# Windowed attention and GLU kernel: V as the stationary operand in column halves, the rotary tables applied before the root, and a new order of the groups in a slot

## The chip, the cores and the metric

The kernel runs on one core of one Trainium2 chip. The metric is the device time of one execution in microseconds (us), the median of several runs. The core's engines are TensorE (PE; its weight loads are shown apart as PEld), VectorE (DVE), ScalarE (ACT), GpSimd (POOL) and SyncE (SP). They run side by side and wait for one another through semaphores; the instructions of one engine run in the order in which they are written.

## The reference

The input is 16 sequences of 128 tokens of width 256. A matrix-LSTM cell between `x` and a context is added first; it is not changed here. Then come six layers of an attention and a feed-forward block:

```python
q = l2norm(q) * qs; k = l2norm(k) * ksc            # 16 heads of 64
q = q * cos * scale + rotate_half(q) * sin * scale
k = k * cos * inv + rotate_half(k) * sin * inv
sim = einsum('bhwie,bhwje->bhwij', bq, bk2) * 8     # window of 64 and the one before
attn = softmax(where(mask, -max, sim), -1)
out = einsum('bhwij,bhwje->bhwie', attn, bv2)
x = out @ Wo + x
x = (a * gelu(gate)) @ W2 + b2 + x                  # after a LayerNorm and W1
```

Both blocks read their input with half of the channels shifted by one token. Everything is float32. With 128 tokens the two windows of a sequence are one banded 128x128 matrix of scores per head.

## The kernel before

After the cell (`m_sweep`) comes `sweep`, which calls `body(n)` on every engine. A body is a pair of sequences in one layer: 8 pairs times 6 layers are 48 bodies, and two more that empty the pipeline. A body has 8 slots, `k` = 0 to 7: a slot is one group of 4 heads of one sequence, 384 slots in all (`s = 8n + k`). The order of work is written out by hand, engine by engine. The attention of one group is spread over several slots. TensorE's part of slot `s` before:

- QK (L351): q and k of group `s` into the PSUM bank `bQK`, six matmuls of 512 columns; ACT squares them (L616), DVE sums them per head and applies a floor (L770, L774), POOL takes the power -1/2 (L1061), DVE multiplies `bQK` by it (L817). DVE multiplies by the first rotary table (L821), POOL by the second in four pieces (L1070), and POOL adds the two (L1077).
- pT (L370): the exponentials of group `s-3` transposed, four matmuls; ACT copies them to SBUF (`PTs`, L633).
- sims (L379): the scores of group `s-2`, 4 matmuls with 64 rows each, the two halves of the rows in turn; DVE adds the band (L791), takes the maximum (L793) and subtracts it (L811), and ACT takes the exponential (L664).
- V (L398): six matmuls of 256 columns into `bV`, copied by ACT into `V65`, in which each head has a 65th column of ones.
- PV (L407): group `s-3`, the transposed probabilities stationary, `V65` moving: 65 columns per head, the 65th being the sum of the softmax. DVE divides by it (L800, L804).
- one piece of the feed-forward block: W1 (L471) in five slots and half a piece in a sixth, W2 (L456) in k = 4 and 5; the output projection Wo (L440) in k = 3 and 7.
- O (L478): PV's result transposed back, two matmuls; ACT copies it to `OTs` (L627).
- TR (L486): the rotated q and k of group `s-1` transposed, four matmuls; DVE copies them (L865) for sims.

A float32 matmul is shown as two PE instructions, so the four matmuls of PV are x8 in the trace; transposes and the split (`F32R`) QK and V matmuls are one each. `residual`, `final_add`, the LayerNorm (`bn_stats`) and the split of the next layer's weights (L884, in the first 38 bodies of the sweep) are DVE's work besides. `bQK`, `bTR`, `bPT`, `bPVO` and `bY` are one bank each, so each is free only when its reader is done. One array, `arena`, holds most SBUF buffers; its name stands for many of them in the rows.

## Time and profile before

| | before |
|---|---|
| median of 3 runs | 3445.32 us (3437.2 to 3448.37) |
| the profiled execution's own time | 3447.22 us |
| its span | 3445.5 us |
| TensorE busy | 3327.5 us (97%), weight loads 2835.5 us (82%) |
| VectorE busy | 2697.4 us (78%) |
| GpSimd busy | 2199.9 us (64%) |
| ScalarE busy | 1636.5 us (47%) |
| chain that ended last | PE 73%, DVE 12%, issue 8%, ACT 5% |

Busy shares are means over the span. Matmuls overlap in time, so how long a group of them holds TensorE is read from the start of one group to the start of the next, not from durations. The chain is the work followed back from the last instruction, at each step to what released it. The granted TensorE clock has a mean of 0.967 and is 1.00, the 2.4 GHz level, in the stretches used below.

### The profile page before, as it was taken

How to read it: one execution, taken by the hardware profiler on the slowest of the kernel's cores; microseconds unless marked ns; L12 is line 12 of the kernel's file. 1: busy time of each engine (PE TensorE's matmuls, PEld its weight loads, DVE VectorE, ACT ScalarE, POOL GpSimd, SP SyncE). 2: the span in 40 equal slices, each digit the busy share in tenths (PEclk: the TensorE clock that was granted, in tenths of full speed). 3: DMA queues.
4: the chain of work that ended last, by engine and by line, in shares of the span. 5: the costliest groups of instructions: out<-in, count | busy, mean ns of one | idle time of the engine just before them, and what ended most of it. 6: DMA issues, size and time to landing. Idle time of an engine off the chain costs nothing.

```text
span 3445.5 us, 70077 instructions
## 1 busy us (share of the span) xinstructions
PE 3327.5 (97%) x21202; PEld 2835.5 (82%) x21202; DVE 2697.4 (78%) x5847; ACT 1636.5 (47%) x3052; POOL 2199.9 (64%) x2727
## 2 busy tenths in 40 slices
PE   7996999999999999999999999999999999999997
PEld 6985788888888888888888888888888888888885
DVE  4657788888888888888888888888888887887884
ACT  3442444544544544544544454455445444444542
POOL 2326766666666667666667666667666667666661
PEclk8558999999999999999999999999999999999999
DMA  4113000002100002100003100003100002000000
GB/s 147 41 41 115 15 14 27 14 33 102 36 14 28 14 33 102 35 15 27 14 20 109 41 15 24 17 14 110 45 14 23 14 1 86 26 0 0 0 0 25
DMA packets 37323, 124.99 MB, mean 36 GB/s; under 512 B 5392, under 2 KB 13200, under 8 KB 36368
## 3 DMA queue, kind: packets, MB, share of 16 engines
q10 hardware_dynamic: 13824, 56.63, 4.5%
q0 software_dynamic: 6528, 37.75, 3.2%
q1 hardware_dynamic: 16784, 28.36, 2.6%
q8 instruction: 88, 1.44, 0.2%
q14 instruction: 99, 0.81, 0.1%
HBM read 82.88 MB, written 39.85 MB: 36 GB/s over the span
## 4 chain that ended last, share of the span: by engine, by line
PE 73%; DVE 12%; issue 8%; ACT 5%; DVEq 1%; POOL 0%; DMA 0%; ACTq 0%; SPq 0%; POOLq 0%
PE bY L471 11%; PE bQK L351 11%; PE bV L440 10%; PE bPVO L407 9%; PE bV L398 8%; PE bSIM L379 6%; PE bV L456 4%; PE bPT L370 3%; PE bTR L486 3%; DVE arena L817 2%; ACT L674 2%; PE bSIM L523 2%; DVE arena L811 2%; PE bPVO L478 1%; DVE arena L865 1%
## 5 line engine op out<-in xcount | busy, mean ns | idle before, releaser
L1070 POOL TENSOR_TENSOR arena<-arena,tabB 128x128 f32<-128x128 f32 x1536 | 855.6, 586 | 603.1 <-DVE arena L817 600.5
L1061 POOL TENSOR_TENSOR rq<-ss,neghalf 128x8 f32<-128x8 f32 x384 | 631.9, 1646 | 336.0 <-DVE ss L774 320.4
L351 PE MATMUL bQK<-Wqkv,xT 128*128 128x512 f32 x2304 | 637.4, 412 | 26.0 <-DVE arena L817 18.8
L616 ACT ACTIVATE arena<-bQK 128x512 f32<-128x512 f32 x384 | 229.3, 597 | 798.6 <-PE bQK L351 797.5
L471 PE MATMUL bY<-zT,W 128*128 128x256 f32 x2112 | 513.7, 384 | 5.9 <-DVE hT L876 3.9
L1077 POOL TENSOR_TENSOR arena<-arena 128x512 f32<-128x512 f32 x384 | 492.2, 1282 | 33.6 <-POOL arena L1070 7.0
L351 PEld LDWEIGHTS bQK<-Wqkv,xT 128*128 128x128 f32 x2304 | 405.8, 189 | 118.0 <-DVE arena L817 20.7
L770 DVE TENSOR_REDUCE ss_raw<-arena 128x8 f32<-128x512 f32 x384 | 262.1, 683 | 243.0 <-ACT arena L616 239.4
L471 PEld LDWEIGHTS bY<-zT,W 128*128 128x128 f32 x2112 | 386.4, 190 | 52.6 <-issue 8.1
L664 ACT ACTIVATE arena<-arena 128x512 f32<-128x512 f32 x384 | 242.1, 631 | 373.6 <-DVE arena L811 370.6
L407 PE MATMUL bPVO<-V,PTs 128*128 128x65 f32 x3072 | 393.4, 271 | 5.3 <-ACT PTs L633 2.0
L407 PEld LDWEIGHTS bPVO<-V,PTs 128*128 128x128 f32 x3072 | 374.1, 191 | 15.8 <-ACT PTs L633 15.0
L398 PE MATMUL bV<-Wqkv,xT 128*128 128x256 f32 x2304 | 374.5, 298 | 0.0
L865 DVE COPY arena<-bTR 128x512 f32<-128x512 f32 x384 | 262.5, 684 | 129.0 <-PE bTR L486 128.9
L440 PE MATMUL bV<-Wo,arena 128*128 128x256 f32 x1536 | 347.5, 379 | 1.2 <-ACT arena L627 1.2
L398 PEld LDWEIGHTS bV<-Wqkv,xT 128*128 128x128 f32 x2304 | 295.8, 189 | 46.6
L440 PEld LDWEIGHTS bV<-Wo,arena 128*128 128x128 f32 x1536 | 284.3, 190 | 36.2 <-ACT arena L627 1.5
L379 PE MATMUL bSIM<-arena 64*128 64x128 f32 x3072 | 274.7, 297 | 25.7 <-DVE arena L865 25.7
L456 PE MATMUL bV<-W,hT 128*128 128x256 f32 (+1 forms) x1152 | 285.2, 389 | 1.9 <-DVE y L756 1.1
L821 DVE TENSOR_TENSOR arena<-arena,tabA 128x512 f32<-128x512 f32 x384 | 267.8, 697 | 18.4 <-DVE arena L817 2.2
L379 PEld LDWEIGHTS bSIM<-arena 64*128 64x128 f32 x3072 | 201.2, 186 | 93.6 <-issue 56.0
L793 DVE TENSOR_REDUCE mx<-arena 128x4 f32<-128x512 f32 x384 | 263.4, 686 | 13.2
(137 smaller groups left out, 5382.9 us busy)
## 6 DMA issues: line engine op xcount, KB each, us to landing
split_dram<-unit_split ACTq DMA_DIRECT2D x48, 768.0 KB, 3.3
Wqkv<-split_dram POOLq DMA_DIRECT2D x24, 1536.0 KB, 6.8
unit<-in_wqkv_dram ACTq DMA_DIRECT2D x48, 384.0 KB, 3.1
W<-in_w_dram SPq DMA_DIRECT2D x30, 256.0 KB, 2.8
Wo<-in_wo_dram SPq DMA_DIRECT2D x6, 1024.0 KB, 4.8
W<-in_w_dram SPq DMA_DIRECT2D x6, 768.0 KB, 4.3
out_dram<-y SPq DMA_DIRECT2D x4, 512.0 KB, 3.6
x<-in_x_dram SPq DMA_DIRECT2D x1, 1792.0 KB, 12.4
```

What stands on the lines that cost most here:

```text
L351: last = mm(bQK[:], xT[second][:, a, c, :], Wqkv[:, g * KC + c, w, 0:2 * GF], start=t == 0, stop=t == len(terms) - 1)
L379: last = mm(bSIM[:, h % 2, (h // 2) * P:(h // 2 + 1) * P], qkT[k % 2][r0:r0 + DH, h // 2, :], qkT[k % 2][r0:r0 + DH, 2 + h // 2, :], start ...
L398: last = mm(bV[:, 0:GF], xT[second][:, a, c, :], Wqkv[:, g * KC + c, w, 2 * GF:QKV], start=t == 0, stop=t == len(terms) - 1)
L407: last = mm(bPVO[:, h * 65:h * 65 + 65], PTs[(k + 1) % 2][:, (h % 2) * 2 + h // 2, :], V65[(k + 1) % 4][:, h, :], start=True, stop=True)
L440: last = mm(bV[:, 0:D], OTs[:, c, :], Wo[:, c, :], start=c == 0, stop=c == OC - 1)
L456: last = mm(bV[:, 0:D], hT[0:fsize[c], c, (k - 4) * P:(k - 3) * P], W2[0:fsize[c], c, :], start=c == 0, stop=c == FC - 1)
L471: last = mm(bY[:, a * TOK:(a + 1) * TOK], W1[:, 2 * chunk + gate, c, :], zT[:, c, :], start=c == 0, stop=c == KC - 1)
L821: V.tensor_tensor(u1[:].rearrange("p (a h d) -> p a h d", a=2, h=HG), qn[:].rearrange("p (a h d) -> p a h d", a=2, h=HG), tabA[:].unsqueez ...
L865: V.tensor_copy(qkT[(k + 1) % 2][:].rearrange("p c t -> p (c t)"), bTR[:]).then_inc(qkt_ready, 1)
L1061: T(rq[:], ss[:], neghalf[:], ALU.pow).then_inc(rq_ready, 1)
L1070: last = T(dst[:, :, lo:lo + DH // 2], src[:, :, hi:hi + DH // 2], tabB[:, a:a + 1, lo:lo + DH // 2].broadcast_to([P, HG, DH // 2]), ALU.mult)
L1077: T(u[k % 2][:], u1[:], u2[:], ALU.add).then_inc(u_ready, 1)
```

## The change

TensorE's order in a slot becomes PV (now of group `s-4`), sims (`s-2`), QK (`s`), V (`s`), pT (`s-3`), TR (`s-1`), W1, Wo, W2, and then the small transposes. In PV, V is stationary (64 columns per head) and the transposed probabilities move (128 columns per head); the result of the heads h = 0, 2 goes to the lower 64 partitions of `bPVO` and that of 1, 3 to the upper. It comes out in the layout that Wo needs, so O (L478) and L804 are gone. `OTs` has two buffers.

The softmax: DVE adds the band and takes the negated maximum; ACT takes one exponential per head with that as its bias and with `accum_out` for the sum; DVE takes the reciprocal of the sums, and POOL multiplies the exponentials by it (`pn`) before they are transposed.

The rotary part: DVE multiplies the raw `bQK` by both tables (`u1`, `u2`), POOL adds (`ua`) and then multiplies by the root `rq`. The tables are built once a layer, not once a pair. The feed-forward pieces move by a slot: W1 stands in k = 7 and 0 to 4, W2 in k = 5 and 6.

The core of the diff:

```diff
-                        for h in range(HG):
-                            last = mm(bPVO[:, h * 65:h * 65 + 65], PTs[(k + 1) % 2][:, (h % 2) * 2 + h // 2, :], V65[(k + 1) % 4][:, h, :],
-                                      start=True, stop=True)
-                        last.then_inc(pv_done, 1)
+                        for h in range(HG):
+                            r0 = DH * (h % 2)
+                            last = mm(bPVO[r0:r0 + DH, (h // 2) * P:(h // 2 + 1) * P], Vs[k % 4][:, h, :],
+                                      PTs[k % 2][:, (h % 2) * 2 + h // 2, :], start=True, stop=True)
+                        last.then_inc(pv_done, 1)
...
                     if live(s, TS):
+                        pe.wait_ge(xts_ready, 2 * n + second + 1)
+                        pe.wait_ge(xlo_ready, 2 * n + second + 1)
...
+                            pe.wait_ge(u12_ready, s)
...
+                        pe.wait_ge(pn_ready, i + 1)
...
-                    i = s - 3
-                    if live(i, TS):
-                        pe.wait_ge(on_ready, i + 1)
-                        for j in range(2):
-                            last = nc.tensor.transpose(bPVO[:, j * P:(j + 1) * P], O[(k + 1) % 2][:, j * P:(j + 1) * P], ident)
-                        last.then_inc(ot_done, 1)
...
-                        fn(pr[k % 2][:], sc[k % 2][:], ACT.Exp).then_inc(exp_ready, 1)
+                        for h in range(HG):
+                            last = fn(pr[k % 2][:, h, :], masked[k % 2][:, h, :], ACT.Exp, bias=nmx[k % 2][:, h:h + 1],
+                                      accum_out=psums[k % 2][:, h:h + 1])
+                        last.then_inc(exp_ready, 1)
...
-                        V.tensor_tensor(sc[k % 2][:], masked[:], mx[:].unsqueeze(2).broadcast_to([P, HG, P]),
-                                        ALU.subtract).then_inc(sub_ready, 1)
...
-                        V.tensor_tensor(qn[:].rearrange("p (h d) -> p h d", d=DH), bQK[:].rearrange("p (h d) -> p h d", d=DH),
-                                        rq[:].unsqueeze(2).broadcast_to([P, 2 * HG, DH]), ALU.mult).then_inc(qn_ready, 1)
...
+                        V.tensor_tensor(u2[:].rearrange("p (g z d) -> p g z d", z=2, d=DH // 2),
+                                        bQK[:].rearrange("p (g z d) -> p g z d", z=2, d=DH // 2)[:, :, ::-1, :],
+                                        tabB[:].rearrange("p g (z d) -> p g z d", z=2), ALU.mult).then_inc(u12_ready, 1)
...
+                        T(pn[(k + 1) % 2][:], pr[(k + 1) % 2][:], rec[(k + 1) % 2][:].unsqueeze(2).broadcast_to([P, HG, P]), ALU.mult).then_inc(pn_ready, 1)
...
+                        T(ua[:], u1[:], u2[:], ALU.add).then_inc(ua_ready, 1)
...
+                        T(u[k % 2][:].rearrange("p (h d) -> p h d", d=DH), ua[:].rearrange("p (h d) -> p h d", d=DH),
+                          rq[:].unsqueeze(2).broadcast_to([P, 2 * HG, DH]), ALU.mult).then_inc(u_ready, 1)
```

TensorE, one slot of W1 in the loop over bodies, before (`arena` is `pr`, `qkT` or `u`, `V_2` one of the four buffers `V65`, `W` the weights W1):

```order
L351 MATMUL bQK<-Wqkv,xT 128x512 x6
L370 MATMUL bPT<-pack,arena 128x128 x4
L379 MATMUL bSIM<-arena 128x128 x4
L398 MATMUL bV<-Wqkv,xT 128x256 x6
L407 MATMUL bPVO<-V_2,PTs 128x65 x4
L466 ISA
L471 MATMUL bY<-zT,W 128x256 x4
L478 MATMUL bPVO<-pack,O 128x128 x2
L486 MATMUL bTR<-pack,arena 128x128 x4
```

and the same kind of slot after the change:

```order
L353 MATMUL bPVO<-PTs,Vs 64x128 x4
L363 MATMUL bSIM<-arena 128x128 x4
L371 REGISTER_ALU
L373 MATMUL bQK<-Wqkv,xT 128x512 x6
L391 MATMUL bV<-Wqkv,xT 128x256 x6
L410 MATMUL bPT<-pack,arena 128x128 x4
L418 MATMUL bTR<-pack,arena 128x128 x4
L427 REGISTER_ALU
L432 MATMUL bY<-zT,W 128x256 x4
```

PV moved to the front, with a 64x128 output where it was 128x65, and stands beside sims; the two O transposes are gone; TR moved ahead of W1.

GpSimd, two slots before (the root, four pieces of the second table, the sum):

```order
L1061 TENSOR_TENSOR rq<-ss,neghalf 128x8
L1070 TENSOR_TENSOR arena<-arena,tabB 128x4x32 x4
L1077 TENSOR_TENSOR arena<-arena 128x512
L1061 TENSOR_TENSOR rq<-ss,neghalf 128x8
L1070 TENSOR_TENSOR arena<-arena,tabB 128x4x32 x4
L1077 TENSOR_TENSOR arena<-arena 128x512
```

and after (L1047 is `pn` of group `s-3`, L1056 the root, L1059 `ua`, L1064 the product with the root):

```order
L1047 TENSOR_TENSOR arena<-arena,rec 128x512
L1056 TENSOR_TENSOR rq<-ss,neghalf 128x8
L1059 TENSOR_TENSOR arena<-arena 128x512
L1064 TENSOR_TENSOR arena<-arena,rq 128x512
L1047 TENSOR_TENSOR arena<-arena,rec 128x512
L1056 TENSOR_TENSOR rq<-ss,neghalf 128x8
L1059 TENSOR_TENSOR arena<-arena 128x512
L1064 TENSOR_TENSOR arena<-arena,rq 128x512
```

The four pieces went to DVE as one instruction; two instructions over 512 columns came in, and the one of the softmax stands behind the root and the product of the slot before.

## Rows read from the trace of the kernel before

**Rows 1.** Busy time by engine in one body: us of PE, PEld, DVE, ACT, POOL.

```profile
1764.60:1829.40 64.80, 63.95 (x420) 54.38 (x418) 53.08 (x110) 32.12 (x60) 45.74 (x57) 1.00 0.26 89
```

**Rows 2.** Timeline of PE, one W1 slot: start us, us, group.

```profile
1829.36 1.65 PE L351 MATMUL bQK<-Wqkv,xT 128*128 128x512 f32 x6
1830.85 0.60 PE L370 MATMUL bPT<-pack,arena 128*128 128x128 f32 x4
1831.38 0.71 PE L379 MATMUL bSIM<-arena 64*128 64x128 f32 x8
1832.02 0.97 PE L398 MATMUL bV<-Wqkv,xT 128*128 128x256 f32 x6
1832.83 1.00 PE L407 MATMUL bPVO<-V,PTs 128*128 128x65 f32 x8
1833.67 1.95 PE L471 MATMUL bY<-zT,W 128*128 128x256 f32 x8
1835.45 0.38 PE L478 MATMUL bPVO<-pack,O 128*128 128x128 f32 x2
1835.67 0.60 PE L486 MATMUL bTR<-pack,arena 128*128 128x128 f32 x4
1836.03 1.65 PE L351 MATMUL bQK<-Wqkv,xT 128*128 128x512 f32 x6
```

**Rows 3.** Timeline of PE: Wo and W2, and Wo a body later.

```profile
1823.60 3.62 PE L440 MATMUL bV<-Wo,arena 128*128 128x256 f32 x16
1827.06 1.89 PE L471 MATMUL bY<-zT,W 128*128 128x256 f32 x8
...
1864.17 2.95 PE L456 MATMUL bV<-W,hT 128*128 128x256 f32 x12
1867.05 0.44 PE L478 MATMUL bPVO<-pack,O 128*128 128x128 f32 x2
...
1888.32 3.62 PE L440 MATMUL bV<-Wo,arena 128*128 128x256 f32 x16
```

**Rows 4.** Timeline of PE: the same Wo in two bodies of the last layer.

```profile
2923.97 3.62 PE L440 MATMUL bV<-Wo,arena 128*128 128x256 f32 x16
...
2988.10 3.62 PE L440 MATMUL bV<-Wo,arena 128*128 128x256 f32 x16
```

**Rows 5.** Timeline of the other engines in the slot of rows 2.

```profile
1831.05 0.60 ACT L616 ACTIVATE arena<-bQK 128x512 f32<-128x512 f32 x1 [4.76 <-PE bQK L351]
...
1831.67 0.69 DVE L770 TENSOR_REDUCE ss_raw<-arena 128x8 f32<-128x512 f32 x1 [0.56 <-ACT arena L616]
...
1832.39 0.17 DVE L774 TENSOR_SCALAR ss<-ss_raw 128x8 f32<-128x8 f32 x1
...
1832.64 1.66 POOL L1061 TENSOR_TENSOR rq<-ss,neghalf 128x8 f32<-128x8 f32 x1 [1.16 <-DVE ss L774]
...
1835.20 0.68 DVE L817 TENSOR_TENSOR arena<-bQK,rq 128x512 f32<-128x512 f32 x1
...
1836.11 2.16 POOL L1070 TENSOR_TENSOR arena<-arena,tabB 128x128 f32<-128x128 f32 x4 [1.80 <-DVE arena L817]
...
1838.43 1.28 POOL L1077 TENSOR_TENSOR arena<-arena 128x512 f32<-128x512 f32 x1 [0.16 <-POOL arena L1070]
```

**Rows 6.** Single lines: instructions, durations ns as least, median, most.

```profile
L1070 POOL TENSOR_TENSOR arena<-arena,tabB x1536: 440/456/1170, 288.7 to 3376.5; 128x128 f32<-128x128 f32 x192
...
L1113 POOL TENSOR_TENSOR arena<-arena,pack x32: 1038/1039/1041, 17.1 to 232.3; 128x512 f32<-128x512 f32 x32
...
L884 DVE TENSOR_TENSOR unit_split<-unit,unit_split x38: 1026/1965/1972, 323.4 to 2721.8; 128x768 fp32r<-128x768 f32 x38
```

**Rows 7.** Groups by line: count, busy us, mean ns.

```profile
L664 ACT ACTIVATE arena<-arena 128x512 f32<-128x512 f32 x384 | 242.1, 631 | 373.6 <-DVE arena L811 370.6
...
L582 ACT ACTIVATE xT<-bPT 128x128 fp32r<-128x128 f32 x97 | 26.9, 277 | 96.3 <-PE bPT L336 96.3
...
L471 PEld LDWEIGHTS bY<-zT,W 128*128 128x128 f32 x2112 | 386.4, 190 | 52.6 <-issue 8.1
```

More of the change, by code:

```diff
@@ L461, in body @@
+                    m, c1 = (n - 1, 0) if k == 7 else (n - 2, k + 1)
+                    if k not in (5, 6) and live(m, NT):
                         if c1 == 0:
@@ new lines, in body @@
+                    if k in (3, 7) and live(G, 2 * NT):
+                        pe.wait_ge(ots_ready, 4 * G + 4)
+                        pe.wait_ge(wo_in, 16 * (G // NB + 1))
+                        if live(s, TS):
+                            pe.wait_ge(v_ready, s + 1)
+                        elif due(G):
+                            pe.wait_ge(y1_ready, G)
+                        for c in range(OC):
+                            last = mm(bV[:, 0:D], OTs[1 if k == 3 else 0][:, c, :], Wo[:, c, :], start=c == 0, stop=c == OC - 1)
+                        last.then_inc(wo_done, 1)
@@ new lines, in body @@
+                    if k in (1, 5):
+                        G = 2 * n + (1 if k == 1 else 2)
+                        if live(G, 2 * NT + 1):
+                            transpose_y(G, 1 if k == 1 else 0, s)
+                    if k == 4 and live(n - 1, NT):
+                        if due(2 * n):
+                            pe.wait_ge(y1_ready, 2 * n)
+                        if live(s - 3, TS):
+                            pe.wait_ge(pts_ready, s - 2)
+                        for b in range(2):
+                            bi = (2 * (n - 1) + b) % NB
+                            last = mm(bPT[:, b * P:(b + 1) * P], shift, y[:, bi, P:D], start=True, stop=True)
+                        last.then_inc(sh_done, 1)
@@ new lines, in body @@
+                    if k == 6 and live(n - 1, NT):
+                        if due(n):
+                            pe.wait_ge(xn_ready, n)
+                        if live(s - 3, TS):
+                            pe.wait_ge(pts_ready, s - 2)
+                        for c in range(KC):
+                            for b in range(2):
+                                last = nc.tensor.transpose(bPT[:, (2 * c + b) * P:(2 * c + b + 1) * P],
+                                                           xn[:, b, c * P:(c + 1) * P], ident)
+                        last.then_inc(zt_done, 1)
@@ new lines, in body @@
+                    m, c1 = n - 2, k
+                    if k in (0, 2, 4) and live(m, NT):
+                        lm = m // NPAIR
+                        act.wait_ge(w1_done, FC * m + c1 + 1)
+                        for a in range(2):
+                            chunk = c1 + a
+                            f = fsize[chunk]
+                            p0 = GATE_ROW if chunk == FC - 1 else 0
+                            last = fn(gel[a][0:f, :], bY[p0:p0 + f, a * TOK:(a + 1) * TOK], ACT.Gelu,
+                                      bias=b1_col[p0:p0 + f, lm, 1, chunk:chunk + 1])
+                        last.then_inc(gelu_ready, 1)
```

449 lines of the change are left out of this document (190 added, 259 removed).

## Prediction

> **What bounds the kernel now.** I looked first at the busy time in one body of the steady part: of 64.8 us TensorE is busy 63.95, VectorE 53.1, GpSimd 45.7 and ScalarE 32.1 [rows 1]. So TensorE sets the pace and only what shortens its own queue, or makes it wait, counts. I then read TensorE's timeline from start to start [rows 2]: QK 1.49, pT 0.53, sims 0.64, V 0.81, PV 0.84, W1 1.78, O 0.22, TR 0.36, together 6.67 us. Without W1 a slot holds TensorE for 4.89 us. Wo adds 3.46 and W2 2.88 [rows 3]. A body is then 8 x 4.89 = 39.1, W1 5.5 x 1.78 = 9.8, Wo 6.9, W2 5.8, and 16 small instructions (input transposes, shift, z transposes) at about 0.1 each, 1.5: 63.1 us. It takes 64.72 from one Wo to the same Wo a body later [rows 3], and 64.13 in the last layer, where L884 is gone [rows 4]. So only 1.6 us a body, 1.0 at the end, are waits. The 48 bodies are some 3090 of the 3445 us; the cell and the ends I leave as they are.
>
> **TensorE's own work.** Two things go and one is dearer.
> - O is gone: 0.22 us a slot [rows 2].
> - PV before: eight pieces at 0.105. Only 65 columns stream in a piece, while each transpose streams 128 columns in 0.11 (O, two in 0.22), so a piece is set by its load of 128 stationary columns, not by the stream. After, each piece streams 128 columns: 8 x 0.107 = 0.86 if one follows the other, half of it, 0.43, if the two column halves run together.
> - Do they? The trace shows it for rows: sims are eight pieces of 128 columns, of alternating row halves, and take 0.64 together with the changes of mode around them; eight in line would be 0.86 without these. So halves of the array do run together. No row shows it for columns.
> - The change of mode costs something: pT is 0.53 from its start to the first of sims, where four transposes are 4 x 0.11 = 0.44, so 0.09 goes to entering; and V, right behind sims, is 0.81. Sims' own 0.64 is 0.43 plus 0.1 after the first pair and 0.1 on leaving. V's six pieces without a change I take as 0.70, an estimate: W1's eight double-pass pieces of 256 columns are 0.22 each, so 0.11 for the stream of a single pass, and the first gap is the stretched one. So one change is 0.2. Before there are two in a slot (into sims and out), after three (into PV, to sims, out).
>
> The slot after: entering 0.09, PV 0.64 (like sims), sims 0.64, QK 1.59 (now the one with the stretched first gap), V 0.70, pT 0.44, TR 0.40: 4.50 us. Against 4.89 that saves 0.39 a slot, 3.1 a body. Bounds for this term: with the columns in line PV is 0.86 + 0.2 = 1.06, the slot is 4.92, and nothing is saved (-0.03 a slot); if column halves need no change of mode it saves 0.6. I take 0.39, because sims is the nearest row. TensorE's own work in a body becomes 63.1 - 3.1 = 60.0.
>
> The Trainium skill ("TensorE: Matmul & The Clock Gate", "Part 3: Packing small matmuls", What overlaps and what doesn't) says that a weight load overlaps with a running matmul only when the row group differs. Both column halves have the same rows. In full mode this trace disagrees: W1's pieces, all of the same rows, follow at 0.22 [rows 2] with loads of 0.19 beside them [rows 7]. Whether it holds among column halves no row shows; it is a rival below.
>
> **VectorE and ScalarE.** VectorE loses L811, L817 and L804 (half as many columns) and gains the second table: with L817's 0.68 for 512 columns [rows 5] and half of it for L804 that is 0.68 x 2 + 0.34 - 0.68, 1.0 us a slot or 8 of the 53 in a body [rows 1]. That is no time by itself; it hides the added reciprocal. ScalarE's one exponential of 0.63 [rows 7] becomes four of 128 columns; the nearest is the copy L582 with 0.28 [rows 7], and the sums are not shown anywhere. Bounds: 0.6 (no more than now) and 2.2 (four at twice L582). I take 1.3. In a slot the exponential may start at about 3.5 us behind QK's start, or 4.7 with a table load, ends by 6.0, and its reader on POOL is due at 7.6. It stays hidden unless it takes over 2.9.
>
> **GpSimd's chain, the new wait.** Before, POOL's work on group `s` was wanted only at TR. Now TensorE's pT in slot `s+1` waits for `pn` of group `s-2`, which stands behind the root, `ua` and the product of slot `s` in POOL's queue; behind pT on TensorE stand TR, W1 and the whole next slot. From QK's start, by [rows 5]: the root starts after 1832.64 - 1829.36 = 3.28, plus 0.1 for the stretched QK, 3.4; it ends at 5.05. Both table products on DVE are ready by 4.7. `ua` like L1077 1.28, to 6.35; a gap of 0.16 (as before L1077); the product x; 0.1; `pn` x. Done at 6.65 + 2x. TensorE wants it at slot + QK + V. In a W1 slot that is 4.50 + 1.78 + 1.59 + 0.70 = 8.57.
> What x is no row shows exactly. L1113, 512 columns with a broadcast operand, is 1.04; L1077 with two full operands is 1.28; the pieces of L1070 are 0.44 for 128 columns, 1.76 for 512 if the cost went by piece [rows 6]. I take 1.15, between the two of the right size, and keep 1.04 and 1.76 as ends. Then pn is done at 8.95 and pT waits 0.4.
> W1 slots come in a row at k = 0, 1, 2; a wait in one gives the next POOL time, so two of three pay: 0.8. At k = 2 the chain W1, gelu, input transposes, ACT, L761's two subtractions stands ahead of the reciprocal on DVE and makes pn late by 0.4 (my estimate). The short slot k = 4 (half of W1, shift: 4.50 + 0.9 + 0.4 = 5.8) pays 0.8.
>
> **VectorE at k = 5 to 7.** The LayerNorm statistics (about 1.7) and L884 now stand together with `final_add`, the input's lower half and `xn`. L884 takes 1.97 where POOL is at work and 1.03 where it isn't [rows 6]. Followed in order, sims at k = 7 finds `qkT` 0.8 late, and the root at k = 6 starts so late that pT at k = 7 waits 0.4. Waits in a body: 0.8 + 0.4 + 0.8 + 0.8 + 0.4 = 3.2, against 1.6 now. Without L884 1.2 of this goes: 2.0.
> At x = 1.04 the sum of waits is about 2.4, at x = 1.28 4.2, at x = 1.76 8.
>
> **The sum.** With L884: 60.0 + 3.2 = 63.2, against 64.7 is -1.5. In the last ten bodies 60.0 + 2.0 = 62.0 against 64.1 is -2.1. The first two bodies, which have no feed-forward work to hide behind, I count at nothing. 36 x 1.5 + 10 x 2.1 = 75 us. The profiled execution took 3447.2, so 3372; the median is 1.9 below it: 3370. Tables once a layer, the dropped column of ones and the two `OTs` buffers cost nothing: they sit on POOL and ACT beside TensorE.
>
> **Rivals.**
> - A, the forecast: column halves together, waits of 2.4 to 4.2. 46 bodies of 62.4 to 64.2: 3340 to 3425. In each case something is left.
> - B, TensorE runs through: column halves together, waits of 1 or less, because the POOL products are near 1.04, the sums on ACT are cheap and VectorE has 8 us less. 46 x (64.6 - 61.0) = 166: 3280, and 3235 if there are no waits at all and less for the mode. For it: VectorE's slack. Against it: pn stands where POOL reaches it last.
> - C, the column halves run in line: own work 63.3, slots longer by 0.4, so waits of only about 1: 64.3, -0.3 a body: 3430. For it: no row shows columns together.
> - D, slower: GpSimd becomes the bound. With x = 1.76 `pn` is done at 10.2, pT waits 1.6 in two of three W1 slots and 2.2 at k = 4; waits of 8 and a body of 68.0: + 3.4 x 46 = 155: 3500. It decides from x = 1.33, where the waits eat the 3.1 and the 1.6. For it: the pieces of L1070, also broadcast; against it, L1113.
> - E, slower: loads don't overlap among column halves. A load of 64 columns is half of the 0.105 above, so a piece is 0.05 + 0.107 and PV 8 x 0.16 + 0.2 = 1.5, the slot 5.35: own work 66.8, waits 1, + 3.2 x 46 = 147: 3490. This is the skill's rule above, taken at its word.
>
> **How the numbers follow.** A 0.52, B 0.23, C 0.10, D 0.09, E 0.03, and 0.03 for a slower start or end. The time is A's, 3370, its own range 3340 to 3425. For 8 in 10 I take most of B in and C's edge: 3265 to 3435. A measurement of this kernel tells a change from none at about 0.3%, 10 us. Faster by over that: A, B and half of C, 0.81; the same: half of C and a little of D's near end, 0.07; slower 0.12.
>
> **What would show it.** From start to start in the new timeline: PV to sims 0.6 (A, B), 1.1 (C) or 1.5 (E); QK 1.6 and V 0.7 behind it; the POOL products of 512 columns at 1.04 to 1.28; waits of PE for POOL at pT in k = 1, 3 and 5, and for DVE at k = 6 and 7; the body at 63.2, in the last layer 62.0. The prediction is wrong in its mechanism if PV takes over 0.9, if TensorE's waits are mostly for ScalarE, or if a POOL product is over 1.33.

## The result

| | us, median | runs |
|---|---|---|
| before | 3441.39 | 4 (3437.2 to 3448.37) |
| after | 3248.11 | 4 (3245.57 to 3251.04) |
| ratio | 0.9437 | 95% interval 0.9416 to 0.9457 |

The change saves 193 us, 5.6%. The forecast was 3370 with a range of 3265 to 3435: the direction is right, and the time lies 17 us below the range. The profiled execution took 3251.04 us with a span of 3249.3, against 3447.2 and 3445.5 before. In the steady part the granted clock is full in both, so times there compare directly.

Of the 196.2 us by which the span is shorter, counted from QK's start to QK's start:

| stretch | before | after | saved |
|---|---|---|---|
| start to the first QK of the loop | 281.75 | 277.27 | 4.5 |
| first two bodies | 119.4 | 107.9 | 11.5 |
| 45 further bodies, up to the last body's QK | 2913.3 (64.74 each) | 2737.6 (60.84 each) | 175.6 |
| last body's QK to the end | 131.1 | 126.5 | 4.6 |

The 4.5 us of the first row are not the change's: up to the loop both kernels do the same work, and in the runs below this stretch takes 265 to 282 us whichever of the two they start from (265 in e8, 282 in e13).

### The profile page after: what moved, and what is told of

It is laid out like the page before. It is cut to its first block, busy times and chain, and to the rows that moved or that the text cites. A ratio compares the mean times of both kernels' runs of the same rounds, so it can differ in the third digit from the quotient of the medians.

```text
span 3249.3 us, 68248 instructions
## 1 busy us (share of the span) xinstructions
PE 3118.8 (96%) x20434; PEld 2570.5 (79%) x20434; DVE 2203.3 (68%) x5075; ACT 2053.5 (63%) x5738; POOL 2103.4 (65%) x1833
## 4 chain that ended last, share of the span: by engine, by line
PE 72%; POOL 13%; issue 6%; DVE 5%; ACT 2%; DMA 1%; DVEq 0%; POOLq 0%; SPq 0%; ACTq 0%
PE bQK L373 14%; PE bY L432 11%; PE bV L444 10%; PE bSIM L363 6%; PE bV L460 6%; PE bPVO L353 5%; PE bPT L410 4%; PE bV L391 4%; PE bTR L418 4%; POOL rq L1056 4%; POOL arena L1047 3%; POOL arena L1059 3%; DVE ss_raw L817 2%; ACT arena L655 2%; POOL arena L1064 2%
## 5 line engine op out<-in xcount | busy, mean ns | idle before, releaser
L1056 POOL TENSOR_TENSOR rq<-ss,neghalf 128x8 f32<-128x8 f32 x384 | 630.5, 1642 | 579.7 <-DVE ss L821 579.1
L672 ACT ACTIVATE arena<-arena,nmx 128x128 f32<-128x128 f32 x1536 | 594.6, 390 | 1.7
L1047 POOL TENSOR_TENSOR arena<-arena,rec 128x512 f32<-128x512 f32 x384 | 399.4, 1040 | 287.9 <-DVE rec L793 287.6
L1059 POOL TENSOR_TENSOR arena<-arena 128x512 f32<-128x512 f32 x384 | 485.4, 1264 | 0.0
L1064 POOL TENSOR_TENSOR arena<-arena,rq 128x512 f32<-128x512 f32 x384 | 403.4, 1051 | 33.6 <-POOL arena L1059 6.8
L817 DVE TENSOR_REDUCE ss_raw<-arena 128x8 f32<-128x512 f32 x384 | 262.6, 684 | 177.3 <-ACT arena L655 171.7
L391 PEld LDWEIGHTS bV<-Wqkv,xT 128*128 128x128 f32 x2304 | 325.0, 189 | 35.2
L391 PE MATMUL bV<-Wqkv,xT 128*128 128x256 f32 x2304 | 333.2, 280 | 0.0
L665 ACT ACTIVATE PTs<-bPT 128x512 f32<-128x512 f32 x384 | 229.3, 597 | 121.2 <-PE bPT L410 106.9
L800 DVE TENSOR_TENSOR arena<-bSIM,pack 128x512 f32<-128x512 f32 x384 | 260.5, 678 | 64.5 <-PE bSIM L363 63.0
L410 PE MATMUL bPT<-pack,arena 128*128 128x128 f32 x1536 | 240.4, 279 | 60.3 <-POOL arena L1047 59.9
L672 ACT ACTIVATION_READ_ACCUMULATOR arena<-arena,nmx 128x1 f32 x1536 | 289.9, 189 | 0.0
L747 DVE TENSOR_TENSOR y<-y,bV 128x256 f32 (+1 forms) x96 | 40.5, 421 | 348.1 <-PE bV L444 348.1
```

Of the source, the lines that this page charges most:

```text
L391: last = mm(bV[:, 0:GF], xT[second][:, a, c, :], Wqkv[:, g * KC + c, w, 2 * GF:QKV], start=t == 0, stop=t == len(terms) - 1)
L410: last = nc.tensor.transpose(bPT[:, h * P:(h + 1) * P], pn[(k + 1) % 2][:, h, :], ident)
L672: last = fn(pr[k % 2][:, h, :], masked[k % 2][:, h, :], ACT.Exp, bias=nmx[k % 2][:, h:h + 1], accum_out=psums[k % 2][:, h:h + 1])
L1047: T(pn[(k + 1) % 2][:], pr[(k + 1) % 2][:], rec[(k + 1) % 2][:].unsqueeze(2).broadcast_to([P, HG, P]), ALU.mult).then_inc(pn_ready, 1)
L1056: T(rq[:], ss[:], neghalf[:], ALU.pow).then_inc(rq_ready, 1)
L1059: T(ua[:], u1[:], u2[:], ALU.add).then_inc(ua_ready, 1)
```

## The profile after

Share of the engines in the whole span, and the chain that ended last, by engine:

```profile
PE 3118.8 (96%) x20434; PEld 2570.5 (79%) x20434; DVE 2203.3 (68%) x5075; ACT 2053.5 (63%) x5738; POOL 2103.4 (65%) x1833
...
PE 72%; POOL 13%; issue 6%; DVE 5%; ACT 2%; DMA 1%; DVEq 0%; POOLq 0%; SPq 0%; ACTq 0%
```

TensorE is still the engine that sets the end. VectorE fell from 78% to 68%, ScalarE rose from 47% to 63%. The window from one body's V at `k` = 2 to the next one's answers to [rows 1]; the numbers behind the engines are busy us and, in brackets, instructions, then the clock (1.00), DMA share and GB/s:

```profile
1801.29:1862.17 60.88, 58.69 (x397) 48.09 (x396) 42.54 (x94) 39.95 (x113) 41.31 (x35) 1.00 0.15 50
```

A body is 60.88 instead of 64.7 us (60.34 instead of 64.13 in the last layer). TensorE has 5.3 us less work in it, by busy time, and 2.2 us idle.

TensorE's timeline in a slot with W1, as [rows 2]; first number the start, second the length with its modelled end:

```profile
1849.06 1.66 PE L373 MATMUL bQK<-Wqkv,xT 128*128 128x512 f32 x6
...
1850.56 0.87 PE L391 MATMUL bV<-Wqkv,xT 128*128 128x256 f32 x6
...
1851.27 0.60 PE L410 MATMUL bPT<-pack,arena 128*128 128x128 f32 x4
...
1851.70 0.60 PE L418 MATMUL bTR<-pack,arena 128*128 128x128 f32 x4
...
1852.14 1.89 PE L432 MATMUL bY<-zT,W 128*128 128x256 f32 x8
...
1853.96 0.66 PE L353 MATMUL bPVO<-PTs,Vs 128*64 128x128 f32 x8
...
1854.55 0.71 PE L363 MATMUL bSIM<-arena 64*128 64x128 f32 x8
...
1855.19 1.66 PE L373 MATMUL bQK<-Wqkv,xT 128*128 128x512 f32 x6
```

From start to start: QK 1.50, V 0.71, pT 0.43, TR 0.44, W1 1.82, PV 0.59, sims 0.64: a slot of 6.13 us, 0.54 less than [rows 2]. Length of each slot, from QK's start to the next QK's start, as the median of bodies 10 to 30:

| k | 0 | 1 | 2 | 3 | 4 | 5 | 6 | 7 | body |
|---|---|---|---|---|---|---|---|---|---|
| before | 6.66 | 6.83 | 6.74 | 9.78 | 8.31 | 8.86 | 7.16 | 10.38 | 64.74 |
| after | 6.13 | 6.51 | 6.97 | 9.59 | 5.72 | 8.05 | 8.30 | 9.59 | 60.88 |

(W2 moves from k = 4, 5 to k = 5, 6, so single columns are not compared.) Waits are left only at pT: V to pT takes 0.71 without a wait, and 0.81, 1.48, 1.14 and 1.17 at k = 1, 2, 5 and 6, together 1.8 us a body. Read in the same way, the waits of a body before are 1.8 us too: 0.7 at QK (0.15, 0.06 and 0.49 at k = 1, 2 and 6), 0.6 at sims of k = 5, and the rest around PV at k = 3 and 7. So the 3.9 us that a body lost are all TensorE's own work, from about 63 to 59.1; the change moved the waits and left their sum. The largest, at k = 2, in the merged timeline of TensorE, VectorE and GpSimd, with the idle time before a row in brackets:

```profile
1801.02 0.29 DVE L758 TENSOR_TENSOR xT<-bPT,xT 128x128 fp32r<-128x128 f32 x1 [2.72 <-ACT xT L582]
...
1801.29 0.86 PE L391 MATMUL bV<-Wqkv,xT 128*128 128x256 f32 x6
...
1801.43 0.17 DVE L793 RECIPROCAL rec<-psums 128x4 f32<-128x4 f32 x1
...
1801.67 1.04 POOL L1047 TENSOR_TENSOR arena<-arena,rec 128x512 f32<-128x512 f32 x1 [1.08 <-DVE rec L793]
...
1802.77 0.66 PE L410 MATMUL bPT<-pack,arena 128*128 128x128 f32 x4 [0.62 <-POOL arena L1047]
```

The input transposes (copied by ScalarE, L582) hold up VectorE's subtractions for the input's lower half (L758), these the reciprocal, it GpSimd's division product, and it pT. In the groups by line (busy us, mean ns, idle us before them):

```profile
L1056 POOL TENSOR_TENSOR rq<-ss,neghalf 128x8 f32<-128x8 f32 x384 | 630.5, 1642 | 579.7 <-DVE ss L821 579.1
...
L672 ACT ACTIVATE arena<-arena,nmx 128x128 f32<-128x128 f32 x1536 | 594.6, 390 | 1.7
L1047 POOL TENSOR_TENSOR arena<-arena,rec 128x512 f32<-128x512 f32 x384 | 399.4, 1040 | 287.9 <-DVE rec L793 287.6
...
L1059 POOL TENSOR_TENSOR arena<-arena 128x512 f32<-128x512 f32 x384 | 485.4, 1264 | 0.0
L1064 POOL TENSOR_TENSOR arena<-arena,rq 128x512 f32<-128x512 f32 x384 | 403.4, 1051 | 33.6 <-POOL arena L1059 6.8
...
L672 ACT ACTIVATION_READ_ACCUMULATOR arena<-arena,nmx 128x1 f32 x1536 | 289.9, 189 | 0.0
```

The product x of the prediction is 1.04 to 1.05, the low end. An exponential is two instructions, 0.39 and a read of the sum with 0.19.

## A second limit that was in the kernel before

TensorE's own work in a W1 slot fell by 0.54 us. Why could the slot follow? Before, QK of the next slot had to wait until `bQK` was read by L817, the product with the root. In [rows 2, 5]: QK starts at 1829.36, the root is done at 1834.30, L817 starts at 1835.20 and ends at 1835.88, the next QK starts at 1836.03. VectorE did not wait for the root in those 0.9 us. It was busy with what stands ahead of L817 in its order of work, the softmax and the division:

```profile
1832.58 0.69 DVE L791 TENSOR_TENSOR arena<-bSIM,pack 128x512 f32<-128x512 f32 x1
...
1833.31 0.69 DVE L793 TENSOR_REDUCE mx<-arena 128x4 f32<-128x512 f32 x1
...
1833.96 0.18 DVE L800 RECIPROCAL rec<-bPVO 128x4 f32<-128x4 f32 x1
1834.26 0.42 DVE L804 TENSOR_TENSOR O<-bPVO,rec 128x256 f32<-128x256 f32 x1
1834.60 0.68 DVE L811 TENSOR_TENSOR arena<-arena,mx 128x512 f32<-128x512 f32 x1
```

In the whole run VectorE waited for the root ahead of L817 only 7 times, 5.2 us together:

```profile
  POOL rq L1061: 5.2, 7
```

So the bank `bQK` has a circle of its own: written by QK, squared, summed, then VectorE's queue, then L817, then the next QK. In the medians L817 ends 6.52, 6.78, 6.69 and 7.10 us behind QK's start at k = 0, 1, 2 and 6, four of the slots with W1, and QK follows 0.06 us later at k = 1, 2 and 6. TensorE's own work in such a slot is 6.67. The two limits were about equal, and a faster TensorE alone would have run into the other.

After, band and maximum stand ahead of the sum, division and subtraction are gone from VectorE, and both table products read `bQK` right behind the floor, without the root. The merged timeline of ScalarE, VectorE and GpSimd in the slot shown in the section before:

```profile
1850.76 0.60 ACT L655 ACTIVATE arena<-bQK 128x512 f32<-128x512 f32 x1 [1.75 <-PE bQK L373]
...
1851.39 0.69 DVE L817 TENSOR_REDUCE ss_raw<-arena 128x8 f32<-128x512 f32 x1 [0.71 <-ACT arena L655]
...
1852.27 0.69 DVE L825 TENSOR_TENSOR arena<-bQK,tabA 128x512 f32<-128x512 f32 x1
1852.36 1.64 POOL L1056 TENSOR_TENSOR rq<-ss,neghalf 128x8 f32<-128x8 f32 x1 [3.28 <-DVE ss L821]
...
1852.88 0.68 DVE L827 TENSOR_TENSOR arena<-bQK,tabB 128x512 f32<-128x512 f32 x1
...
1853.98 1.27 POOL L1059 TENSOR_TENSOR arena<-arena 128x512 f32<-128x512 f32 x1
...
1855.40 1.04 POOL L1064 TENSOR_TENSOR arena<-arena,rq 128x512 f32<-128x512 f32 x1 [0.16 <-POOL arena L1059]
```

The bank is free at 1853.56, 4.50 us behind QK's start, and QK comes at 6.13: 1.6 us of room. The experiments test this, the two lanes of PV, and the waits at pT. Ratios are to the kernel before, measured beside each run; its median was 3434 to 3441 us, so differences of a few us between runs say nothing.

## Experiments: the parts alone

**e2_before_no_O**: the kernel before without its transposes of O.

```diff
-  for j in range(2): nc.tensor.transpose(bPVO[:, j*P:(j+1)*P], O[...], ident)   # TensorE, ot_done
-  act.wait_ge(ot_done, i + 1)
+  act.wait_ge(on_ready, i + 1)
```

> The kernel before without the two O transposes (it leaves out the transposition of the attention's result). Theory 1: 0.22 us in each of 384 slots, -84 us on 3441, or 3357. Rival (waits): the wait for the division on VectorE goes too and the gain is over 110 us, or the freed time turns into waits and it is under 50.

Measured 3422.87, ratio 0.9946 (0.9926 to 0.9966): 18 us for 0.22 us of TensorE in each of 384 slots, 84. The body is 64.21. What ate the rest, by TensorE's waits (us in total, times, longest) and timeline:

```profile
PE bQK L351 <- DVE arena L809: 54.2, 50, 3.1
```
```profile
1831.63 0.60 PE L480 MATMUL bTR<-pack,arena 128*128 128x128 f32 x4
1832.34 1.65 PE L351 MATMUL bQK<-Wqkv,xT 128*128 128x512 f32 x6
```

TR to QK takes 0.71 here, against 0.36 in [rows 2]: QK waits for the product that frees the bank (L809). The W1 slots at k = 1, 2 and 6 did not get shorter at all: 6.92, 6.74 and 7.38 against 6.83, 6.74 and 7.16. The second limit is real, and the rival (under 50 us) holds, not theory 1.

**e3_before_pv_cols**: e2, and V stationary in column halves.

```diff
-  mm(bPVO[:, h*65:h*65+65], PTs[...][:, (h%2)*2+h//2, :], V65[...][:, h, :])
+  mm(bPVO[DH*(h%2):..., (h//2)*P:(h//2+1)*P], V65[...][:, h, 0:DH], PTs[...][:, (h%2)*2+h//2, :])
```

> The kernel before in its old order, without the O transposes and with V stationary in column halves (it leaves out the transposition and takes no sum of the softmax). Theory 1: PV from start to start goes from 0.84 to about 0.67 us, a change of mode in and out included, so -65 us more than without the O transposes alone: about 3292. Rival (each change of mode costs as much as the overlap gains, and the new order is what pays): within 15 us of the run without the O transposes.

Measured 3372.87, ratio 0.98 (0.9768 to 0.9831), body 63.58. PV falls from 0.84 to 0.59; V, now between sims and another change of mode, is 0.89 instead of 0.81. Both expectations missed (3292, or within 15 us of e2). TR to QK now exceeds 0.36 by 0.10, 0.55, 0.39 and 1.15 at k = 0, 1, 2 and 6: over the 45 bodies the excess is 93 us, against 33 in the kernel before. VectorE waited for the root ahead of the product (here L810) 5.2 us in all, as before. So without O and with the column halves, in the old order, the gain is about 70 us. TensorE's own work in a W1 slot is 6.33 here, against 6.67 before and 6.13 after: the last 0.2 comes from the new order, with PV and sims side by side and V behind QK.

**e4_before_rotary**: the kernel before with only the new rotary part.

```diff
-  dve.wait_ge(rq_ready, s + 1)
-  V.tensor_tensor(qn, bQK, rq, mult);  V.tensor_tensor(u1, qn, tabA, mult)
+  V.tensor_tensor(u1, bQK, tabA, mult);  V.tensor_tensor(u2, bQK_swapped, tabB, mult)
-  T(rq, pow); 4 x T(u2, qn, tabB, mult); T(u, u1, u2, add)              # GpSimd
+  T(rq, pow); T(ua, u1, u2, add); T(u, ua, rq, mult)
```

> The kernel before with the rotary part of the changed one: raw q and k times both tables on VectorE, the root last on GpSimd. Theory 1: TensorE's own work is the same, so the steady bodies stay at 64.7 less at most 0.3 us; only the first two bodies, where nothing hides the chain, gain some 5 us each: 3420 to 3441. Rival (waits): the earlier release of the bank of QK takes most of the 1.6 us of waits a body away: -50 us or more.

Measured 3463.86, ratio 1.0068 (1.0047 to 1.0088): 0.7% slower, and both expectations missed. (Its tables are still built once a pair, in the larger form, 0.8 us more of GpSimd's time a body.) In the old order on VectorE both products stand behind the division and the subtraction. At k = 0, 1 and 2 the root is done 1.3 to 1.5 us before the second of them starts, and that one ends 6.96 to 7.12 us behind QK's start, later than L817 did, and the slots are 7.17, 7.02 and 7.02:

```profile
PE bQK L351 <- DVE arena L819: 48.0, 99, 2.2
```

Taking the root out of the bank's circle gains nothing where VectorE's queue is what makes the circle long. One part gives -70, the other +22, and the whole, with the new order and the four exponentials, -193. The parts are no sum.

**e13_root_first**: the kernel after, with the rotary part as it was.

```diff
-  V.tensor_tensor(u1, bQK, tabA); V.tensor_tensor(u2, bQK_swapped, tabB)
+  dve.wait_ge(rq_ready, s + 1)
+  V.tensor_tensor(qn, bQK, rq); V.tensor_tensor(u1, qn, tabA)
   # GpSimd: 4 x T(u2, qn, tabB), T(u, u1, u2, add) behind the root
```

> The changed kernel in its new order, with only the rotary part as before: root first, product with it on VectorE, first table on VectorE, second table in four pieces on GpSimd. Theory 3 (before, QK's bank is released 6.6 us behind QK's start because VectorE's product waits for the root and stands behind the division and the subtraction; the new order needs a release within 6.1): here the release is at 3.4 + 1.65 + 0.75 = 5.8, just in time for QK, but VectorE stands still for 1.7 us a slot for the root, so the copy for sims and the maximum are late: +1 to +3 us a body, +50 to +150 us on 3248. Rival (only TensorE's own work counts): within 20 us of 3248.

Measured 3770.79, ratio 1.0955 (1.0927 to 1.0984): +522 on the kernel after, where +50 to +150 was expected. With band, maximum and division out of the way, the product stands directly behind the floor, and VectorE now stands still at every root. What is queued behind it, the copy of the transposed q and k (L862), comes late to sims:

```profile
DVE arena L825 <- POOL rq L1057: 674.2, 384, 1.9
...
PE bSIM L363 <- DVE arena L862: 361.4, 282, 4.1
```

The bank is not what holds TensorE up here: it is free 5.68 us behind QK's start, and QK comes 2.0 us or more later. At k = 4 the circle is QK, root (done at 4.95), product (5.68), first table, copy (7.00), sims, next QK at 7.70, since sims stands ahead of QK in the new order; in the kernel after that slot is 5.72. GpSimd is on the chain that ended last with 42%, against 13% after. So the new order can't bear VectorE's wait for the root at this place. A product behind the copy, with the copy out of the wait's way, was not run, so it isn't shown that the root must come last.

**e10_pv_cols_qn_early** (e3) and **e11_before_qn_early** (before) move only the product with the root ahead of reciprocal, division and subtraction on VectorE, to free the bank sooner.

```diff
+  dve.wait_ge(rq_ready, s + 1);  V.tensor_tensor(qn, bQK, rq, mult)      # ahead of rec
   V.reciprocal(rec, ...); V.tensor_tensor(O, ...); V.tensor_tensor(... subtract)
-  dve.wait_ge(rq_ready, s + 1);  V.tensor_tensor(qn, bQK, rq, mult)
```

> The kernel of the run before_pv_cols (old order, no O, column halves) with VectorE's product of the bank of QK and the root moved ahead of the reciprocal, the division and the subtraction. Theory 2 (in the kernel before the loop QK, square, sum, root, product, next QK is 6.7 us long in a W1 slot, as long as TensorE's own work, and swallows what is taken from TensorE): the loop becomes about 5.7, W1 slots go from 6.75-6.9 to about 6.25 and the body from 63.6 to 61 or less: -100 to -130 us on 3373. Rival (the subtraction and the division, now later, are as much in the way, or the loop wasn't the reason): within 30 us of 3373.

> The kernel before with only that product moved ahead. Theory 2: TensorE's own work stays 6.67 in a W1 slot, so the shorter loop gains only the waits: 0 to -0.6 us a body, -25 us at most, on 3440. Rival (the loop was the one bound and TensorE only looked full): W1 slots fall below 6.6 and the total by 50 us or more.

Measured 3525.88 (1.0266, 1.0235 to 1.0298) and 3584.99 (1.0436, 1.0403 to 1.0468): both expectations missed, by 150 us and more. The wait of QK did go: TR to QK is 0.36 in the W1 slots. But VectorE, which had hardly ever waited for the root, now does so in most slots (337 of 384). The subtraction behind it comes late to ScalarE, which waits for it 751 us in e10 instead of 371 before, and PV then waits for ScalarE's copy of the transposed probabilities (`PTs`). In e10:

```profile
DVE arena L793 <- POOL rq L1055: 145.3, 337, 1.8
```
```profile
PE bPVO L408 <- ACT PTs L628: 147.2, 139, 1.6
```

To free the bank sooner, both the wait for the root and the queue in front of the reader have to go; the change does both.

**e8_v_behind_qk**: the kernel before with V moved from behind sims to directly behind QK.

```diff
+  mm(bV, ...)            # V, behind QK
   pT; sims
-  mm(bV, ...)
```

> The kernel before with V directly behind QK on TensorE, ahead of pT and sims. Theory (V behind sims paid 0.2 us for the change of mode that it doesn't pay behind QK): V from start to start 0.81 to 0.70, and PV behind sims pays some of it back, 0.05 to 0.1: in W1 slots 6.67 becomes 6.6 to 6.65 us, -2 to -25 us in all, unless V then waits for residual and final_add. Rival (own forecast, every change of mode costs 0.2 wherever it stands): W1 slots unchanged at 6.67.

Measured 3436.06, ratio 1.0005 (0.9984 to 1.0027). V is 0.70 instead of 0.81, but sims 0.76 and PV 0.94 instead of 0.64 and 0.84: the stretched gap moves to whoever follows. TensorE's own work in a W1 slot is 6.77, 0.10 more than before. The wait of QK at k = 6 went in exchange (6.77 for that slot against 7.16). No gain by itself.

## Experiments: how the column halves run

**e1_cols_in_line**: the kernel after, heads issued in the order 0, 2, 1, 3, so that two pieces of one half stand next to each other. **e9_one_half**: all heads in one half (it leaves out the upper half of the attention's result; ScalarE's copy reads 64 partitions).

```diff
-  for h in range(HG):
+  for h in (0, 2, 1, 3):                                    # e1
-  mm(bPVO[r0:r0+DH, (h//2)*P:(h//2+1)*P], Vs[...], ...)
+  mm(bPVO[0:DH, h*P:(h+1)*P], Vs[...], ...)                  # e9
```

> The changed kernel, with the heads of PV in the order 0, 2, 1, 3, so that neighbouring matmuls go to the same column half. Theory 1 (the column halves run together, and TensorE's own work is what the change saved): of the four steps of 0.105 us in PV seven are left, PV goes from 0.59 to 0.90 us, 2.5 us a body, some of it hidden by waits that shrink: +90 to +115 us on 3248. Rival (the gain came from waits that went, and the halves' overlap matters little because the weight loads overlap anyway): at most +25 us.

> The changed kernel with all four heads of PV in the same (lower) column half, one 128-column stretch of the bank each (its attention result is therefore wrong in the upper half; ScalarE copies 64 partitions). In the run with the halves in line PV stayed at 0.59 us, in four steps as before, so the order of the heads doesn't matter. Theory 1 (the halves are two lanes that run side by side, in whichever order they are issued): with one lane all eight pieces follow one another, PV 0.59 becomes 1.0 us, +3.3 us a body less what the waits at pT give back: +90 to +140 us on 3248. Rival (pieces of 64 columns are cheap by themselves, 0.05 us each, and pairs in the record are two passes of one matmul): PV stays at 0.59, no change.

TensorE's timeline in e1 and in e9:

```profile
1808.84 0.67 PE L353 MATMUL bPVO<-PTs,Vs 128*64 128x128 f32 x8
1809.43 0.72 PE L363 MATMUL bSIM<-arena 64*128 64x128 f32 x8
```
```profile
1813.65 1.09 PE L352 MATMUL bPVO<-PTs,Vs 128*64 128x128 f32 x8
1814.67 0.72 PE L362 MATMUL bSIM<-arena 64*128 64x128 f32 x8
```

e1 missed its expectation: 3251.68, ratio 0.9437 (0.9411 to 0.9463), the time of the kernel after, PV still 0.59; the pieces start in pairs 13 ns apart instead of 6. e9 does what e1 was meant to: PV 1.02, 3362.25, ratio 0.9783 (0.9753 to 0.9814), 114 us more. The halves are two lanes that run side by side whatever the order of issue. They are worth 0.43 us a slot on TensorE, 3.4 in a body; the body of e9 is 63.3, 2.4 longer than 60.88. The rest is waits at pT that the longer slots took in: V to pT is 0.71, 1.06, 0.71 and 1.18 at k = 1, 2, 5 and 6, together 0.8 us of waits instead of 1.8.

## Experiments: the waits at pT

**e5_no_pn**: the kernel after without the division product; pT reads the exponentials.

```diff
-  pe.wait_ge(pn_ready, i + 1);  nc.tensor.transpose(bPT, pn[...][:, h, :], ident)
+  pe.wait_ge(exp_ready, i + 1); nc.tensor.transpose(bPT, pr[...][:, h, :], ident)
-  T(pn, pr, rec, mult)          # GpSimd
```

> The changed kernel without the multiplication by the reciprocal of the softmax's sum on GpSimd; the exponentials themselves are transposed (it leaves out the division). Theory (of 2 us of waits a body that are left, those at pT for GpSimd are 1.2 at k = 2, 5 and 6): -1.2 us a body, -55 us. Rival (the waits reappear at the next thing that is late, sims for VectorE or W1 for ScalarE): under 20 us.

Measured 3168.25, ratio 0.9226 (0.919 to 0.9261), body 59.12, V to pT 0.70 or 0.71 in every slot. It prices all waits at pT: 80 us, 1.76 a body, more than the 55 expected. Only one wait took their place, at k = 2, where PV to sims is 0.85 instead of 0.59. TensorE's own work in a body is then at most 59.1.

**e6_rec_first** puts the reciprocal first in VectorE's slot; **e7_pn_on_dve** puts it and the product there.

```diff
+  V.reciprocal(rec[(k+1)%2], psums[(k+1)%2])                # e6, e7: first in the slot
+  V.tensor_tensor(pn[(k+1)%2], pr[...], rec[...], mult)      # e7 only, and not on GpSimd
```

> The changed kernel with the reciprocal of the sums first in VectorE's slot, ahead of the lower half of the input, residual, final_add and the product of the feed-forward block. Theory (at k = 2 and 6 the reciprocal is late because it stands behind the lower half of the input, which waits for ScalarE): the 0.6 us wait at k = 2 and 0.27 at k = 6 go: -0.8 us a body, -35 us. Rival (GpSimd itself is late): within 8 us of the changed kernel.

> The changed kernel with reciprocal and product of the softmax both first in VectorE's slot, GpSimd free of it. Theory (GpSimd's queue makes pT late and VectorE has 30% free): like the run without the product, -50 us. Rival (VectorE becomes late instead at sims and with the tables): no gain or up to +40 us.

e6 measured 3244.41, ratio 0.9434 (0.94 to 0.9468): V to pT at k = 2 falls from 1.48 to 0.98, but at k = 3 and 7 it rises from 0.70 to 1.00 and 1.08; VectorE now waits 205 us for the exponentials, with more queued behind that wait, instead of 90. No gain, a miss. e7 measured 3293.91, ratio 0.958 (0.9547 to 0.9614), some 45 us slower than the kernel after: the waits at pT are gone but for k = 6 (V to pT 1.12, and V itself 0.32 late there), but sims waits for the copy of the transposed q and k, PV to sims being 1.44 and 1.91 at k = 1 and 5:

```profile
PE bSIM L363 <- DVE arena L865: 106.2, 104, 2.3
```

**e14_one_exp**: the subtraction and the sum back on VectorE, one exponential of 512 columns.

```diff
-  for h in range(HG): fn(pr[:, h], masked[:, h], Exp, bias=nmx[:, h], accum_out=psums[:, h])
+  fn(pr, masked, Exp)                                          # ScalarE
+  V.tensor_tensor(masked, masked, nmx, subtract);  V.tensor_reduce(psums, pr, add)
```

> The changed kernel with the softmax's subtraction and sum as two instructions of 512 columns on VectorE (0.6 and 0.7 us a slot) and one exponential of 0.63 on ScalarE. Theory 3 (the new order is fast because VectorE's slot, 44 of 60.9 us a body, has room; another 1.3 us a slot takes it to 55 and it becomes late at pT and sims): +1 to +2.5 us a body, +50 to +120 us on 3248. Rival (ScalarE's four exponentials and four reads, 2.3 us a slot, were the tight place, and the exchange is even or a gain): -20 to +20 us.

Measured 3388.31, ratio 0.9844 (0.9819 to 0.9869), +140, above the +120 that theory 3 allowed; body 64.15. VectorE is busy 81%, and the reciprocal, behind more work, comes late:

```profile
PE bPT L412 <- POOL arena L1051: 153.1, 200, 1.7
```

So the work that the four exponentials take off VectorE is needed for the gain, though they are dearer on ScalarE: without it 140 of the 193 us are gone.

**e12_pn_ahead_of_u**: GpSimd's division product of group s-2 between `ua` and `u` instead of that of s-3 ahead of the root; the reciprocal to the end of VectorE's slot.

```diff
-  T(pn[(k+1)%2], ...)   # i = s-3, ahead of the root
   T(rq, pow); T(ua, u1, u2, add)
+  T(pn[k%2], pr[k%2], rec[k%2], mult)   # i = s-2
   T(u, ua, rq, mult)
```

> The changed kernel with GpSimd's product of the softmax one slot earlier, between the sum of the two rotary products and the product with the root, and the reciprocal at the end of VectorE's slot. Theory: pT's product is done about 7.6 us behind QK's start, ahead of the 8.4 at which TensorE wants it, and the product for TR at 8.7, wanted at 8.8: most of the 1.8 us of waits a body at pT goes: -40 to -60 us on 3248. Rival (the exponentials of group s-2 are too late for GpSimd in the slots with a table load, and push the rotary product behind TR): between -15 and +40 us.

Measured 3197.51 (3184.3 to 3200.96), ratio 0.93 (0.9271 to 0.9329): the best version, 51 us below the kernel after, with the same arithmetic, as expected. The body is 59.76; V to pT is 0.70 everywhere. Left are pT to TR, 0.60 and 0.86 at k = 1 and 5 instead of 0.43 (here TR waits for `u`), and PV to sims, 0.79 at k = 2 instead of 0.59:

```profile
PE bTR L418 <- POOL arena L1065: 11.5, 43, 0.5
```

**e15_split_later**: e12 with ScalarE's part of the split of the next layer's weights one slot later, against the wait at k = 5.

```diff
-  elif k == 4:
+  elif k == 5:
```

> The kernel of the run pn_ahead_of_u with ScalarE's part of the weight split at k = 5 instead of 4, where a table load and the gelu stand already. Theory (pT and TR at k = 5 wait 0.2 and 0.4 us because the exponential of k = 4 ends 6.4 us behind QK's start): that wait goes in the 38 bodies with a split, 0.4 to 0.6 us each: -10 to -22 us on 3197. Rival (the split's VectorE half at k = 5 is late instead): +-8 us.

Measured 3198.73 (3191.9 to 3208.02), ratio 0.9298 (0.9276 to 0.9321): no change, 0.87 at k = 5. The cause named for it falls. The traces of e12 and e15 show another: in each of the 21 bodies read, ScalarE loads a table of 1.28 us ahead of the exponentials of k = 4, 3.46 us behind QK's start. VectorE then waits 1.42 us for them with the reciprocal, and the division product and `u` follow one another on GpSimd until TR. No run moves that load.

## Why the prediction was wrong, and what it had right

The mechanism was right, TensorE's own work with the column halves side by side; two terms of the sum were sized wrongly, and the short ends were put at nothing.

- **TensorE bounds it, O and PV are what goes.** Right: 96% busy, and the savings of the slot are in those rows.
- **The column halves run together** (A and B against C and E). Right: PV is 0.59, and 1.02 in one half; E wanted 1.5. The Trainium skill ("TensorE: Matmul & The Clock Gate", "Part 3: Packing small matmuls", What overlaps and what doesn't) has weight loads overlap with running matmuls only where the row group differs. This trace disagrees among column halves too: all pieces of PV have the same rows, and pairs of them follow at 0.103 us with loads of 0.14 beside them.
- **The waits, 3.2 a body: the step that failed most.** They are 1.8, 1.4 us a body less. The run of W1 slots pays 0.1 (0.8 was forecast), k = 2 pays 0.78 (0.4), the slot behind the short one 0.44 (0.8), k = 6 and 7 together 0.47 (1.2), and sims never waits. Two sizes in it were off. x is 1.04, taken as 1.15; by the prediction's own words that makes 2.4. And the split of the next layer's weights on VectorE (L884 before, L867 after) was priced at 1.2 us of waits a body, where it costs 0.54 (60.88 against 60.34 without it).
- **"L884 takes 1.97 where POOL is at work and 1.03 where it isn't" is misread.** GpSimd was at work in all 38. Each L884 ends 0.81 or 0.82 us after the end of the GpSimd product that runs when it starts. That product had 1.15 us left in 36 cases and 0.22 in the two short ones. After the change L867 meets one with 0.58 left in 37 of 38 cases, and takes 1.39:

```profile
1877.67 1.28 POOL L1077 TENSOR_TENSOR arena<-arena 128x512 f32<-128x512 f32 x1
...
1877.80 1.96 DVE L884 TENSOR_TENSOR unit_split<-unit,unit_split 128x768 fp32r<-128x768 f32 x1
```
```profile
1828.33 1.04 POOL L1064 TENSOR_TENSOR arena<-arena,rq 128x512 f32<-128x512 f32 x1
...
1828.79 1.40 DVE L867 TENSOR_TENSOR unit_split<-unit,unit_split 128x768 fp32r<-128x768 f32 x1
```

- **The slot after, 4.50: the other term, off by 0.15.** It measures 6.13 - 1.78 = 4.35. QK is 1.50, not 1.59: its stretched first gap (0.34 against 0.235) was there before as well (0.32, behind TR), so sims ahead of it adds nothing. PV is 0.59, not 0.64: the first step in column halves is 0.154, in row halves 0.207. Entering (now from W1 to PV) costs 0.04, not 0.09, and TR is 0.44, not 0.40. Eight slots give 1.2 us a body; TensorE's own work, 60.0 in the forecast, is at most 59.1.
- **The sum.** Own work 0.9 and waits 1.4 make 2.3 us a body. The 45 bodies alone saved 175.6 us, 101 more than the 75 forecast for all; the whole miss is 121 between 75 and the 196 of the profiles.
- **"The first two bodies I count at nothing", and the end too.** The two bodies gave 11.5 and the end 4.6, some 16 us. By the prediction's own rate of 0.39 a slot the two bodies were worth 6, since without feed-forward work they still have the same eight slots; what gave the other 5 stays open. The remaining 4.5 us are the scatter of the start.
- **What the prediction did not see** is the second limit, VectorE's queue ahead of the bank's reader. It priced what VectorE lost (1.0 us a slot) as "no time by itself"; yet that queue decides when QK may follow. It was luck that this didn't count: the change happens to remove that limit together with TensorE's work. For O and the column halves in the old order the same sum would have been far too high: 70 us came (e3). No run takes the new order on VectorE alone, so how the gain divides among order, softmax and rotary part stays open; e13 and e14 show only that neither the rotary nor the softmax part can be left out as it was tried there, and e4 that the rotary part alone gains nothing. That the forecast is e3's time, 3372.87, is a coincidence.
- **Rival B (3280, waits of 1 or less)** came closest. Its body was 61.0, the measured one 60.88, but by luck: its waits were too few by 0.8 and its own work too dear by 0.9. **D** (x above 1.33) is out at 1.04. The times given for D and E are also mis-added: 3445 + 155 is 3600 and 3445 + 147 is 3592, not 3500 and 3490; neither enters the forecast. ScalarE is hidden, as said, though its share rose by 16 points.

## What to carry to other kernels

Before pricing a saving on the bounding engine, walk the circle of each of its buffers (written, read, freed) beside the engine's own sum. Where both are about as long as the slot, most of the saving is lost until the second one is shortened too: e2 kept 18 of 84 us. Then look at what the buffer's reader really waited for. Here its program waits for the slow root, but the trace has it wait for its own engine's queue, and taking the root away alone (e4) made things worse. Moving a wait earlier on an engine that works in order moves it onto everything behind (e10, e11, e13). Parts that each cost or save little alone can be worth several times as much together, so a part's own run is no estimate of its share.
